# Gate logits of two normalisations: gate as weights, 512 tokens streamed, small transposes back

### What is the reference?

```python
xn = _layernorm(x, axis=-1)                                # x: 4 x 1024 x 256, float32
...
logits = jnp.einsum('bsd,ed->bse', hidden_states, gate_w)  # layer 0, hidden_states = xn, 16 experts
...
xn = _layernorm(x, axis=-1)
...
scores_BSN = jnp.einsum('bsd,nd->bsn', x, Wr) + br         # layer 1, x = xn, 8 experts
```

### What was edited?

The gate (128 features x experts) becomes the stationary operand and 512 tokens are streamed through it, twice per batch, into one bank (`LINES`, bank 6). ScalarE evicts each half to SBUF, and after the scaled rows of the batch have been turned, TensorE turns the lines back into tokens x experts by 8 transposes. The scaled rows are turned through two banks in place of three.

```diff
@@ -163,10 +163,12 @@
         var_made, r_made, r2_made = s.sem("var_made"), s.sem("r_made"), s.sem("r2_made")
         stage_made, scaled_made = s.sem("stage_made"), s.sem("scaled_made")
         stage_ps, stage_read, scaled_ps, scaled_read = (s.sem(n) for n in ("stage_ps", "stage_read", "scaled_ps", "scaled_read"))
-        log_ps, log_read = s.sem("log_ps"), s.sem("log_read")
+        log_ps = s.sem("log_ps")
+        lines_ps, lines_read = s.sem("lines_ps"), s.sem("lines_read")
+        lines = [s.sb(f"lines{u}", CH, rows=n_exp) for u in range(2)]
         xn_out, x2_out, h_out = s.sems("xn_out"), s.sem("x2_out"), s.sems("h_out")
         less_max, expd, masks, counted = (s.sem(n) for n in ("less_max", "expd", "masks", "counted"))
-        LOG = ps[7]
+        LOG, LINES = ps[7], ps[6]
         TABLES = 0 if first else 5
 
         def rows8(dram, b):
@@ -390,10 +392,6 @@
             def _(pe):
                 pe.wait_ge(consts, 16 * (4 + TABLES) + ONE)
 
-                def xn_turned(b, i, c):
-                    at = c * N + b * T + i * P if first else c * T + i * P
-                    return (xnT if first else turned[b % 2])[:, at:at + P]
-
                 def turn_stage(b):
                     for j in range(4):
                         half, c = j // 2, j % 2
@@ -404,31 +402,40 @@
                             last = pe.transpose(ps[j][:, i * P:(i + 1) * P], stage[b % 2][:, at:at + P], ident[:, :])
                         last.then_inc(stage_ps, 1)
 
+                def lines_of(b, half):
+                    pe.wait_ge(stage_read, 4 * b + 2 * half + 2 + ONE)
+                    pe.wait_ge(lines_read, 2 * b + half + ONE)
+                    for c in range(KC):
+                        at = c * N + b * T + half * CH if first else c * T + half * CH
+                        last = pe.matmul(LINES[0:n_exp, :], gate_w[:, c * n_exp:(c + 1) * n_exp], (xnT if first else turned[b % 2])[:, at:at + CH],
+                                         start=c == 0, stop=c == KC - 1)
+                    last.then_inc(lines_ps, 1)
+
                 def logits(b):
                     for i in range(GT):
                         if i % 4 == 0:
-                            pe.wait_ge(stage_read, 4 * b + 2 * (i // 4) + 2 + ONE)
-                        for c in range(KC):
-                            last = pe.matmul(LOG[:, log_at(b, i):log_at(b, i) + n_exp], xn_turned(b, i, c), gate_w[:, c * n_exp:(c + 1) * n_exp],
-                                             start=c == 0, stop=c == KC - 1)
+                            pe.wait_ge(lines_read, 2 * b + i // 4 + 1 + ONE)
+                        last = pe.transpose(LOG[:, log_at(b, i):log_at(b, i) + n_exp], lines[i // 4][:, i % 4 * P:(i % 4 + 1) * P], ident[0:n_exp, 0:n_exp])
                     last.then_inc(log_ps, 1)
 
                 def turn_scaled(b):
                     pe.wait_ge(scaled_made, b + 1 + ONE)
                     for j in range(4):
                         half, c = j // 2, j % 2
-                        if 4 * b + j >= 3:
-                            pe.wait_ge(scaled_read, 4 * b + j - 2 + ONE)
+                        if 4 * b + j >= 2:
+                            pe.wait_ge(scaled_read, 4 * b + j - 1 + ONE)
                         for i in range(4):
                             at = (half * 4 + i) * C + c * P
-                            last = pe.transpose(ps[4 + (4 * b + j) % 3][:, i * P:(i + 1) * P], scaled[b % 2][:, at:at + P], ident[:, :])
+                            last = pe.transpose(ps[4 + j % 2][:, i * P:(i + 1) * P], scaled[b % 2][:, at:at + P], ident[:, :])
                         last.then_inc(scaled_ps, 1)
 
                 for b in range(QT):
                     pe.wait_ge(stage_made, b + 1 + ONE)
                     turn_stage(b)
+                    for half in range(2):
+                        lines_of(b, half)
+                    turn_scaled(b)
                     logits(b)
-                    turn_scaled(b)
                 if not first:
                     pe.wait_ge(masks, 1 + ONE)
 
@@ -450,9 +457,14 @@
                     if first:
                         dst = xnT[:, c * N + b * T + half * CH:c * N + b * T + (half + 1) * CH]
                     else:
-                        act.wait_ge(log_ps, b + ONE)
+                        act.wait_ge(lines_ps, 2 * b + ONE)
                         dst = turned[b % 2][:, c * T + half * CH:c * T + (half + 1) * CH]
                     act.activation(dst, ps[j], ACT.Copy).then_inc(stage_read, 1)
+
+                def lines_evicted(b, half):
+                    act.wait_ge(lines_ps, 2 * b + half + 1 + ONE)
+                    act.wait_ge(log_ps, b + ONE)
+                    act.activation(lines[half][:, :], LINES[0:n_exp, :], ACT.Copy).then_inc(lines_read, 1)
 
                 def rescaled(b):
                     u = b % 2
@@ -472,7 +484,7 @@
                         if b == 3:
                             act.wait_ge(h_out[1], 16 * KC + ONE)
                         dst = (d.at_h if b == 0 else tall[b % 2])[:, c * T + half * CH:c * T + (half + 1) * CH]
-                    act.activation(dst, ps[4 + (4 * b + j) % 3], ACT.Identity, scale=gain[:, c:c + 1], bias=off[:, c:c + 1]).then_inc(scaled_read, 1)
+                    act.activation(dst, ps[4 + j % 2], ACT.Identity, scale=gain[:, c:c + 1], bias=off[:, c:c + 1]).then_inc(scaled_read, 1)
 
                 if not first:
                     squash(0)
@@ -480,6 +492,8 @@
                 for b in range(QT):
                     for j in range(4):
                         stage_evicted(b, j)
+                    for half in range(2):
+                        lines_evicted(b, half)
                     if not first:
                         rescaled(b)
                         if b + 2 < QT:
```

### Where does the old version spend its time?

One profiled execution on the slowest core, in us unless ns is written; L12 is line 12 of the kernel. 1 busy time (PEld: TensorE's weight loads), 2 busy tenths in 40 slices (PEclk: granted clock), 3 DMA queues, 4 the chain that ended last, 5 costly groups with the idle time before them and its releaser, 6 DMA issues. The chain is left out here.

```text
span 2714.9 us, 45734 instructions
## 1 busy us (share of the span) xinstructions
PE 2490.7 (92%) x14584; PEld 1728.2 (64%) x14585; DVE 1288.0 (47%) x3160; ACT 1132.6 (42%) x2593; POOL 536.7 (20%) x485
## 2 busy tenths in 40 slices
PE   6999996999992689999999999999999998999993
PEld 6445553555551556666666666666666667999993
DVE  5454542211224546556566566565655653333334
ACT  3122121111112446666666666666666664222222
POOL 3000002444423133233111111111111110111113
PEclk8999998999995589999999999999999999999997
DMA  5001012876434333222211112111221124667796
GB/s 183 31 31 46 15 46 94 255 215 179 116 70 119 125 117 101 78 85 82 57 31 46 46 44 56 39 39 46 62 55 46 54 66 156 240 235 240 243 332 225
DMA packets 144829, 295.30 MB, mean 109 GB/s; under 512 B 16784, under 2 KB 102560, under 8 KB 134400
## 3 DMA queue, kind: packets, MB, share of 16 engines
q1 hardware_dynamic: 123824, 251.62, 29.0%
q0 software_dynamic: 20944, 42.94, 6.2%
HBM read 193.83 MB, written 67.12 MB: 96 GB/s over the span
## 5 line engine op out<-in xcount | busy, mean ns | idle before, releaser
L1364 DVE CUSTOM_DVE_ANT_0 at_p<-at_ps,atk_mask 128x640 f32<-128x640 f32 (+7 forms) x512 | 375.7, 753 | 262.7 <-PE at_ps L1228 147.9
L1282 ACT ACTIVATE at_pT<-at_ps 128x512 f32<-128x512 f32 (+1 forms) x640 | 327.1, 554 | 214.8 <-PE at_ps L1228 213.3
L1275 ACT ACTIVATE at_p<-at_p,at_nmax 128x640 f32<-128x640 f32 (+7 forms) x512 | 391.5, 768 | 58.1 <-DVE at_nmax L1364 55.8
L1307 POOL TENSOR_TENSOR at_qkT<-at_raw,at_swapped 128x1024 f32<-128x1024 f32 x64 | 150.8, 2356 | 1033.7 <-DVE at_swapped L1379 1033.7
L1228 PEld LDWEIGHTS at_ps<-atk_ident,at_p 128*128 128x128 f32 x2304 | 255.6, 141 | 142.6 <-issue 127.6
L1394 DVE SCALAR_TENSOR_TENSOR late_y<-at_ps,at_inv,late_y 128x256 f32<-128x256 f32 x512 | 215.1, 477 | 224.5 <-PE at_ps L1249 205.8
L1228 PE MATMUL at_ps<-atk_ident,at_p 128*128 128x128 f32 x2304 | 316.1, 278 | 5.3 <-ACT at_pT L1282 3.3
L1218 PE MATMUL at_ps<-at_qkT 64*128 64x512 f32 (+3 forms) x1536 | 292.5, 499 | 6.9 <-POOL at_qkT L1307 3.8
L1239 PE MATMUL at_ps<-at_pT,at_v 128*64 128x256 f32 (+1 forms) x2560 | 277.2, 363 | 0.0
L1200 PE MATMUL at_ps<-atk_h,atk_w 128*128 128x512 f32 x512 | 242.7, 597 | 15.5 <-SPq L1074 15.5
L1239 PEld LDWEIGHTS at_ps<-at_pT,at_v 128*64 128x64 f32 x2560 | 172.2, 136 | 99.4 <-issue 21.2
(11 more groups left out here) (214 smaller groups left out, 3300.0 us busy)
## 6 DMA issues: line engine op xcount, KB each, us to landing
moe_w<-in_w_w SPq DMA_DIRECT2D x53, 1028.0 KB, 4.5
at_swapped<-at_raw SPq DMA_DIRECT2D x256, 128.0 KB
late_w<-in_w_w SPq DMA_DIRECT2D x18, 1028.0 KB, 4.4
atk_w<-in_w_qkv SPq DMA_DIRECT2D x32, 384.0 KB
slot_in<-ex_zero SPq DMA_DIRECT2D x9, 1032.0 KB
xn_n<-n_stage SPq DMA_DIRECT2D x8, 1024.0 KB, 4.6
ex_wg<-in_w_eg SPq DMA_DIRECT2D x16, 512.0 KB
ex_wu<-in_w_eu SPq DMA_DIRECT2D x16, 512.0 KB
```

Of the source, the lines that this page charges most:

```text
L1275: act.activation(buf, buf, ACT.Exp, bias=nmax[:, unit:unit + 1], scale=-1.0, accum_out=rsum[:, unit:unit + 1]).then_inc(exp_done, 1)
L1282: act.activation(dst, ring[RING_BANK[part][ev]][:, 0:(i1 - i0) * P].rearrange("p (k c) -> p k c", c=P), ACT.Copy).then_inc(t_read, 1)
L1307: pool.tensor_tensor(out=qkT[x][:, :].rearrange("p (m t) -> p m t", m=2)[:, :, half * CH:(half + 1) * CH], in0=raw[half][:, :].rearrange(" ...
L1364: dve.tensor_tensor_reduce(out=p[unit % LAG][:, 0:(n[0] + 1) * P], in0=scores(*n), in1=mask[:, T - (n[0] + 1) * P:T], scale=-1.0, scalar=3 ...
```

### How fast was the old version?

| what | value |
|---|---|
| median of three runs | 2710.64 us (2710.22 to 2716.63) |
| profiled execution: time, span | 2716.68 us, 2714.9 us |
| TensorE busy | 2490.7 us, 92% of the span |
| ScalarE busy / VectorE busy | 1132.6 us / 1288.0 us |
| first normalisation, TensorE from its first to its last turn | 19.1 to 64.5 us |
| second normalisation, TensorE from its first to its last turn | 863.1 to 927.8 us |
| logits of one batch (L412), first normalisation, batches 0 to 3 | 7.01, 4.22, 4.31, 4.38 us |
| logits of one batch (L412), second normalisation, batches 0 to 3 | 6.84, 6.84, 6.84, 4.26 us |
| eviction of a bank by ScalarE (L455), 128x512 | 598 ns |
| granted clock of TensorE, 855 to 897 us | 0.50 |

### What was expected?

TensorE was taken to pace the first normalisation, a ScalarE and VectorE chain the second. Adding +7 us and likely +28 us (24 to 33) gave +35 us: 2745 us predicted, range 2731 to 2757.

### What happened to the run time?

Change in run time: +0.92%.

| | before | after |
|---|---|---|
| median | 2713.56 us (2710.22 to 2716.63, 4 runs) | 2736.32 us (2736.17 to 2736.70, 4 runs) |
| ratio | | 1.0092, 95% interval 1.0080 to 1.0105 |
| profiled execution, span | 2714.9 us | 2734.9 us |
| TensorE busy | 2490.7 us | 2480.3 us |
| ScalarE busy / VectorE busy | 1132.6 / 1288.0 us | 1139.3 / 1287.9 us |

The account below looks back on a forecast made before the run.

Parts of the forecast that it names:

- The chain through squash: Second normalisation, batches 0 and 1: ScalarE evicts both line halves before rescaling and squash; +7.7 us each, +4.5 at high clock.
- Batch 2: Second normalisation, third batch: ScalarE's evictions ahead of its rescaling cost about 5 us.
- The last batch: Second normalisation, last batch: VectorE's routing waits behind rescaling (3.29 us), scaled turns (3.65) and transposes; +9 to +12 us.
- The sum of the second normalisation: Second normalisation, all batches: +24 to +33 us, likely 28, as TensorE may rise to 2.4 GHz in part.
- The first normalisation: First normalisation, four batches: 0.9 us less and 2.3 more each, plus about 1.2 at its end; +7 us.
- the wait on the bank: First normalisation, each batch: both halves use one bank, so TensorE waits for an eviction with its handoffs, about 0.9 us.
- the scaled turns on two banks: First normalisation, each batch: turning the scaled rows through two banks loses some 0.3 us.
- the transposes: First normalisation, each batch: 8 small transposes added on TensorE, about 1.1 us.
- streams: First normalisation, each batch: 8 records of 512 columns take 6.8 us at low clock, 3.4 at high, winning nothing or 0.9.
- the late copy of the logits: End of the first normalisation: a late copy adds about 1.2 us.
- The strongest way to the other side: Both normalisations: wide matmuls bring the high clock, waits hide behind transfers; saves 10 us, 2700 us; chance of faster 0.02.

### Why was the prediction right and where it was wrong?

**The main cause.** The second normalisation is bound for the most part by a chain through ScalarE and VectorE, not by TensorE. The change put two evictions, each behind a TensorE stream, ahead of ScalarE's rescaling and squash, and it put the transposes that the routing needs behind the scaled turns of the last batch. With the second normalisation changed alone the kernel took 2735.03 us against 2710.48 (+24.6, of the same size as the +22.8 of the whole change); with the same work in it but these two orders mended it took 2714.94 against 2710.76 (+4.2). The prediction named both orders.

**The chain through squash (predicted 4.5 to 7.7 us in each of batches 0 and 1).** The step said that ScalarE must wait for and evict both halves of the lines before it can rescale and squash, and that VectorE waits for the squash. Right, at the low end: the batches grew by 5.2 and 4.4 us, from 20.17 and 20.32 to 25.34 and 24.76, and ScalarE's two waits and two evictions add up to the first of these (1.92 + 0.59 + 2.06 + 0.59). TensorE came to the high clock in or before the lines, so their first four records took 2.59 or 1.88 us and the second four 1.88; at the low clock four take 3.57. With the lines evicted behind the squash both batches took what they had taken before, 20.17 and 20.32 us.

**Batch 2 (predicted about 5 us).** Mis-sized: 2.4 us, from 13.60 to 15.97. Here TensorE goes from one batch to the next without a wait for VectorE, so its clock counts: its streams ran at the high one (1.89 and 1.88 us), where the forecast priced such streams at the low one, 3.4 us. With the second normalisation changed alone the same batch spent more time at the low clock and grew by 4.3 us.

**The last batch (predicted 9 to 12 us).** The step said that the routing, which had begun right behind the logits, now waits for the rescaling, the scaled turns and the transposes. Right: 9.9 us, from 7.28 to 17.15 between the batch's first turn and the routing. With the transposes ahead of the scaled turns this batch took 8.38 us.

**The sum of the second normalisation (predicted 24 to 33, likely 28).** Its terms at their low ends add up to 23. Measured were 21.9 us in the trace, under the range, and 24.6 with this half changed alone, within it. The excess is batch 2 and batches 0 and 1 at the low end.

**The first normalisation (predicted +7 us): this step failed.** The change in it alone gave a ratio of 1.0001, interval 0.9992 to 1.0011, at most 3.0 us more. Four of its terms were near: 0.77 us for the wait on the bank (0.9 predicted), 0.43 for the scaled turns on two banks (0.3), 0.66 for the transposes (1.1), 3.7 of streams (3.4). The 1.2 us for the late copy of the logits did not show: the first layer began 3.09 us behind TensorE's last record, where it had been 3.16. What failed above all was to keep the durations of before for the work around the logits: in the trace of the changed kernel the turns of a batch took 1.97 us where they had taken 2.99, and the scaled turns with their wait 2.8 where they had taken 3.65. TensorE sets the pace there, and with the narrow logits its clock falls in some executions: a batch took 10.42 us in the profiled kernel before, with the granted clock at 0.50 in the scaled turns, and 8.79 us in another execution of the same instructions that held 1.00. The wide form takes 9.74 us from the second batch on, at 1.00 in both of its traces. It loses about 1 us a batch against the one and wins 0.7 against the other; from the first turn to the first layer the five traces with the narrow form took 45.2 us in the mean, and the two with the wide form 44.6 and 43.8. That wide streams help to hold the clock was also seen by adding two to the narrow logits of each batch: from the second batch on the turns then took 1.9 to 2.2 us in place of 2.9 to 3.1, but in the first batch the clock still fell to 0.50.

In the Trainium skill, "TensorE: Matmul & The Clock Gate", Part 1, activity releases TensorE's clock and the moment varies from run to run. The traces agree that it varies: the same instructions of the first normalisation reached the first layer at 60.61 to 67.65 us in five kernels. That a busy TensorE keeps the clock they do not bear out: in the kernel before, it fell from 1.00 to 0.50 at 49.1 us, within narrow logits that left no idle time.

**The strongest way to the other side (high clock in both stretches, 2700 us).** The high clock did come, in the first normalisation almost wholly and in the second in part, but ScalarE's order kept the second slow. The predicted 2745 us lay 9 us above the measured 2736.32, inside the range. About 6 us of the excess are the first normalisation (7 predicted, 1.1 measured with it changed alone), the rest the second.

### What carries over to other kernels?

Before giving an engine new work, look at what stands behind it in that engine's own order: here 1.2 us of evictions cost 5 us a batch, as ScalarE stood waiting for TensorE with the squash behind it, and moving them behind the squash made them free in the two batches that wait for it. Place the piece that the next stage needs where its engine idles anyway: the small transposes took 1 us and stood behind 8 us. And when TensorE sets the pace, compare several executions of the kernel before; if the granted clock moves within the stage, one trace is not a baseline.

### What did the runs show of the hardware?

- Streaming 512 columns through a 16-column gate held the granted clock at 1.00 with idle gaps of 0.77 and 0.43 us in each batch; 32 records of 16 columns, one right behind the other and 100% busy, let it fall from 1.00 to 0.50 in the kernel before (at 49.1 us), and in another execution 32 such records kept 1.00 throughout (3.74 us for them). A full busy share is no sign of the high clock.
- Transposes ran at the high clock: 16 in 1.97 us behind wide streams, against 3.65 at the low one. The Trainium skill, "TensorE: Matmul & The Clock Gate", Part 4, says that the full rate does not engage for transposes; these traces differ. In the changed kernel the granted clock was 1.00 over 47.30 to 50.00 us, which holds only transposes, and in the kernel before it rose from 0.50 to 1.00 at 45.5 to 46 us, when TensorE had done nothing but transposes since 40.01 us.
- The clock fell in a wait of 3.60 us of TensorE (records of 512 columns took 3.57 us for four behind it) and held over waits of 0.77 us. It also held over a wait of 3.86 us in batch 2 of the changed kernel (eight turns behind it took 1.09 us) and fell behind these (the next eight took 1.97), so the length of the wait alone did not decide.
- A low clock shows more surely in the durations than in its record: in the first batch before, the record shows 1.00 while 32 records took 7.01 us, as long as at 0.50 in the second normalisation (6.84).
- ScalarE took 0.59 us to evict 16 or 8 rows of 512 and 0.60 us for 128 rows of 512: narrow lines are not cheaper to evict.
